# First expert routing moved into the cross attention's steps, with one scratch region per expert, and first attention staggered by one sequence

## What was changed

First attention: queries, keys and values of two sequences are kept at once, the score banks grow from two to three, and the weighted values of sequence b-1 are interleaved with the scores of sequence b, the projections of b+1 with the turned scores of b. Cross attention: the routing of a sequence starts two sequences behind, in the same steps; choices are made in groups of 2, 2, 2, 1 and 1 sequences, and the scatters go out two to a step (up to eight in the last steps). Each expert has a scratch region of 32 tiles (264 tiles of 128 KB in all, cleared in four transfers), so a slot is known from a running base; the expert stage reads the row of its tile from a table. The expert weights load beside the cross attention. The number of steps goes from 37 to 44.

```diff
-            sp.dma_start(g.slots_x.rearrange("(p r) d -> p r d", p=P),
-                         g.zero_row[:, :].unsqueeze(1).broadcast_to([P, SLOT_TILES, D])).then_inc(g.zeroed, 16)
+            for part in range(ZERO_PARTS):
+                rows = (E * EXPERT_TILES + E) // ZERO_PARTS
+                sp.dma_start(g.slots_x.rearrange("(n p r) d -> n p r d", n=ZERO_PARTS, p=P)[part],
+                             g.zero_row[:, :].unsqueeze(1).broadcast_to([P, rows, D])).then_inc(g.zeroed, 16)
...
+            for b in range(B + 1):          # first attention, TensorE
+                if b < B:
+                    scores(b, 0)
+                    scores(b, 1)
+                if b + 1 < B:
+                    norm.tensor(b + 1)
                 for t in range(TB):
+                    if b > 0:
+                        weighted(b - 1, t)
+                    if b < B and t < 2:
+                        scores(b, t + 2)
+                if b < B:
+                    shift_row(b)
+                    if b + 1 < B:
+                        query_and_key(b + 1)
+                    for t in range(TB):
+                        turned_scores(b, t)
+                        if b + 1 < B and t in (1, 2):
+                            value(b + 1, t - 1)
...
+class StreamedChoice:                       # every dependent DVE operation is a link
+    def link(self, dve, ins):
+        self.links += 1
+        ins.then_inc(self.chain, 1)
+        dve.wait_ge(self.chain, self.links)
...
+    def slots(self, dve, gr, t, n, bank):
+        dve.wait_ge(self.counted, gr + 1)
+        block = lambda u, v: bank[:, u * E:v * E].rearrange("p (t e) -> p t e", e=E)
+        self.link(dve, dve.tensor_tensor(self.POS[:, 0:n, :], block(0, n), self.by_tile(self.base[:, :], n), ALU.add))
+        dve.tensor_tensor(self.base[:, :], bank[:, n * E:(n + 1) * E], self.base[:, :], ALU.add).then_inc(self.taken, 1)
...
+        GROUPS = ((0, 2), (2, 2), (4, 2), (6, 1), (7, 1))
-        STEPS = NT + 5
+        STEPS = (B + 3) * TB
+        def routed(i, t):
+            return i // TB - 2 if i % TB == t and 0 <= i // TB - 2 < B else None
+        def chosen(i, t):
+            return [(gr, b * TB, n * TB) for gr, (b, n) in enumerate(GROUPS) if i == (b + n + 2) * TB + t]
+        def scattered_until(i):
+            done = 0
+            for s in range(i):
+                ready = sum(n * TB for b, n in GROUPS if (b + n + 2) * TB + 2 < s) * 2
+                done = min(ready, done + (2 if s < NT + TB else 2 * TB))
+            return done
...
+                if routed(i, 0) is not None:          # DVE, in each step
+                    rnorm.vector_stats(routed(i, 0))
+                if routed(i, 1) is not None:
+                    r = routed(i, 1)
+                    rnorm.vector_rows(r, free=[(sorted_[r % RROWS], r // RROWS * 16 * 2 * TB)], buf=r % RROWS)
+                for gr, t, n in chosen(i, 0):
+                    route.probabilities(dve, gr, n)
+                    route.pick(dve, 0, n)
+                for gr, t, n in chosen(i, 1):
+                    route.pick(dve, 1, n)
+                    route.shares(dve, t, n)
+                if routed(i, 3) is not None:
+                    keep_logits(routed(i, 3))
+            route.words(dve)
+            route.pack(dve)
...
+            def tile_row(i):                          # expert stage, SyncE
+                word = g.tile_rows[0:1, i:i + 1] if isinstance(i, int) else g.tile_rows[0:1, bass.ds(i, 1)]
+                return sp.value_load(word, min_val=0, max_val=E * EXPERT_TILES + E - 1)
-                sp.dma_start(xin[:, place, :], rows_x[i]).then_inc(x_in[place], 16)
+                sp.dma_start(xin[:, place, :], rows_x[tile_row(i)]).then_inc(x_in[place], 16)
```

More of the change, by code:

```diff
@@ L21 @@
 EPS = 1e-5
+E = 8
+SLOT_TILES = 72
+UNROLL = 4
+EXPERT_WORDS = SLOT_TILES // UNROLL + 1
+FIELDS = UNROLL + 2
+EXPERT_TILES = NT
+ZERO_PARTS = 4
 def after(eng, sem, count):
@@ L78, in __init__ @@
         self.rows = [sb(f"xn{i}", [P, TB, D]) for i in range(depth)]
-        self.columns = [sb(f"xnT{i}", [P, KT, S]) for i in range(depth)]
+        self.columns = columns or [sb(f"xnT{i}", [P, KT, S]) for i in range(depth)]
         self.xn, self.xnT = self.rows[0], self.columns[0]
@@ L222, in l0_attention @@
         bq2, bk2, bv = sb("bq2", [P, 1]), sb("bk2", [P, 1]), sb("bv", [P, D])
-        qhi, qlo, khl = (sb(n, [P, S], F32R) for n in ("qhi", "qlo", "khl"))
-        v1 = sb("v1", [P, TB, D + 1])
+        qhi, qlo, khl = (sb(n, [P, 2, S], F32R) for n in ("qhi", "qlo", "khl"))
+        v1 = sb("v1", [P, 2, TB, D + 1])
         negmax = sb("negmax", [P, TB])
@@ L262, in _ @@
             norm.gpsimd(0)
-            def body(b, nxt):
+            norm.gpsimd(1)
+            for b in range(B):
                 pool.wait_ge(norm.rows_done, b * TB + TB)
-                pool.tensor_tensor(g.x[:, bass.ds(b * TB, TB), :], g.x[:, bass.ds(b * TB, TB), :], norm.xn[:, :, :],
+                pool.tensor_tensor(g.x[:, b * TB:(b + 1) * TB, :], g.x[:, b * TB:(b + 1) * TB, :], norm.xn[:, :, :],
                                    ALU.add).then_inc(res_done, 1)
-                if nxt is not None:
-                    norm.gpsimd(nxt)
-            over_sequences(pool, body)
+                if b + 2 < B:
+                    norm.gpsimd(b + 2)
         @block.tensor
@@ L287, in body, with value, scores, shift_row @@
                     last.then_inc(qk_done, 1)
[L289 to L294, removed]
+            def value(b, i):
+                pe.wait_ge((q_lo, k_done)[i], b + 1)
+                for t in (2 * i, 2 * i + 1):
                     for k in range(KT):
-                        last = pe.matmul(proj[:, t // 2, (t % 2) * D:(t % 2 + 1) * D], norm.xnT[:, k, t * P:(t + 1) * P],
+                        last = pe.matmul(proj[:, i, (t % 2) * D:(t % 2 + 1) * D], norm.xnT[:, k, t * P:(t + 1) * P],
                                          wv[:, k, :], start=k == 0, stop=k == KT - 1)
[L298 to L308, removed]
+                last.then_inc(v_done, 1)
+            def scores(b, t):
+                pe.wait_ge(q_lo, b + 1)
+                pe.wait_ge(k_done, b + 1)
+                if t < 3:
+                    after(pe, exp_done, (b - 1) * TB + t + 2)
+                else:
+                    pe.wait_ge(max_done, b * TB + t - 2)
+                for n, q in enumerate((qhi, qlo)):
+                    last = pe.matmul(score[:, (8 * b + t) % 3, :], q[:, b % 2, t * P:(t + 1) * P], khl[:, b % 2, :], start=n == 0, stop=n == 1)
+                last.then_inc(s_done, 1)
+            def shift_row(b):
                 pe.wait_ge(max_done, b * TB + TB)
@@ L314, in body @@
                 last.then_inc(shift_done, 1)
-                if nxt is not None:
-                    norm.tensor(nxt)
-                for t in range(TB):
[L319 to L336, removed]
@@ L337, in _, with turned_scores @@
-            over_sequences(pe, body)
+            def turned_scores(b, t):
+                pe.wait_ge(shift_lo, b + 1)
+                if t == 3:
+                    pe.wait_ge(exp_done, b * TB + 1)
+                u, keys = (8 * b + 4 + t) % 3, khl[:, b % 2, t * P:(t + 1) * P]
+                pe.matmul(score[:, u, :], keys, qhi[:, b % 2, :], start=True, stop=False)
+                pe.matmul(score[:, u, :], keys, qlo[:, b % 2, :], start=False, stop=False)
+                pe.matmul(score[:, u, :], ones_r[:, :], shift_hl[:, :], start=False, stop=True).then_inc(st_done, 1)
@@ new lines, in weighted @@
+            def weighted(b, t):
+                pe.wait_ge(v_kept, b * 2 + 2)
+                pe.wait_ge(exp_done, b * TB + TB)
+                if t < 2:
+                    after(pe, v_kept, (b + 1) * 2 + t + 1 if b + 1 < B else 0)
+                else:
+                    pe.wait_ge(x_done, b * TB + t - 1)
+                for j in range(TB):
+                    last = pe.matmul(proj[:, t % 2, 0:D + 1], prob[:, j, t * P:(t + 1) * P], v1[:, b % 2, j, :],
+                                     start=j == 0, stop=j == TB - 1)
+                last.then_inc(o_done, 1)
@@ new lines, in _ @@
+            norm.tensor(0)
+            query_and_key(0)
+            for i in range(2):
+                value(0, i)
+            for b in range(B + 1):
[4 more added lines that the diff above has]
+                    norm.tensor(b + 1)
+                for t in range(TB):
+                    if b > 0:
[10 more added lines that the diff above has]
+                            value(b + 1, t - 1)
@@ L341, in _, with query_and_key @@
             act.wait_ge(loaded, LOADS)
-            norm.scalar(0)
[L344 to L349, removed]
+            def query_and_key(b):
+                act.wait_ge(qk_done, b * 2 + 1)
+                after(act, st_done, (b - 1) * TB)
+                act.activation(qhi[:, b % 2, :], proj[:, 0, :], ACT.Identity, bias=bq2[:, 0:1]).then_inc(q_hi, 1)
+                act.wait_ge(qk_done, b * 2 + 2)
```

(143 more changed lines are left out.)

267 lines of the change are left out of this document (176 added, 91 removed).

## The program it belongs to

```python
x = x + _L0_attn_ref(_layernorm(x), ...)        # single head, d_qk 64, softmax, + its own input
x = x + _L0_xattn_ref(_layernorm(x), ctx, ctx, mask, ...)   # 16 heads, 64 context rows
x = x + _L0_ffn_ref(_layernorm(x), ...)         # 8 experts, top 2
x = x + ...                                     # layer 1: attention, cross attention, ffn

def _L0_ffn_ref(x, router_w, router_b, w1, b1, w2, b2):
    logits = jnp.einsum('bsh,he->bse', x, router_w) + router_b
    probs = jax.nn.softmax(logits, axis=-1)
    topk_p, topk_i = jax.lax.top_k(probs, TOP_K)
    topk_p = topk_p / jnp.sum(topk_p, axis=-1, keepdims=True)
    for e in range(NUM_EXPERTS):
        w = jnp.sum(jnp.where(topk_i == e, topk_p, 0.0), axis=-1)
        h = jax.nn.relu(jnp.einsum('bsh,hf->bsf', x, w1[e]) + b1[e])
        y = jnp.einsum('bsf,fh->bsh', h, w2[e]) + b2[e]
        out = out + w[..., None] * y
```

## Baseline

| what | value |
|---|---|
| median of three runs | 2680.76 us (2679.78 to 2696.95) |
| profiled execution | 2688.81 us, span 2687.1 us |
| TensorE (PE) busy | 2288.1 us, 85% of the span |
| VectorE (DVE) busy | 1182.4 us, 44% |
| ScalarE (ACT) busy | 675.3 us, 25% |
| GpSimd (POOL) busy | 610.0 us, 23% |
| mean granted TensorE clock | 0.916 |
| DRAM written | 49.28 MB |

### Profiler output for the unedited kernel

The page is one execution under the profiler, slowest core; times in us unless marked ns, Lnnn a source line. Parts: engine busy times, 40 slices in busy tenths (PEclk is TensorE's granted clock), DMA queues, the critical chain, the costliest instruction groups (busy, mean ns, idle before and its releaser), DMA issues. The chain is left out here.

```text
span 2687.1 us, 35728 instructions
## 1 busy us (share of the span) xinstructions
PE 2288.1 (85%) x10898; PEld 1600.9 (60%) x10899; DVE 1182.4 (44%) x3373; ACT 675.3 (25%) x1301; POOL 610.0 (23%) x780
## 2 busy tenths in 40 slices
PE   5887788711999946888888878989999999999998
PEld 3555355610777734455555546776677777777776
DVE  2442798641333345666666534554322222222244
ACT  1211344200111122444444432211222212222221
POOL 1110577345000042333332220011700000000053
PEclk9998899755999976899988979978999999999999
DMA  6000000412122223333333300005411110010033
GB/s 221 0 0 20 1 1 1 173 53 86 61 64 62 65 60 85 74 80 78 82 76 72 64 18 4 5 32 201 166 37 31 33 34 31 31 35 31 26 94 98
DMA packets 122399, 160.46 MB, mean 60 GB/s; under 512 B 21106, under 2 KB 90546, under 8 KB 122034
## 3 DMA queue, kind: packets, MB, share of 16 engines
q1 hardware_dynamic: 110002, 125.53, 16.7%
q0 software_dynamic: 12288, 33.57, 3.9%
HBM read 75.68 MB, written 49.28 MB: 47 GB/s over the span
## 5 line engine op out<-in xcount | busy, mean ns | idle before, releaser
L1459 PE MATMUL e_up_ps<-e_wgu,e_xT 128*128 x1152 | 344.9, 452 | 0.0
L1565 DVE TENSOR_TENSOR e_h<-e_act_g,e_up_ps 128x344 f32<-128x344 f32 x208 | 106.7, 513 | 475.8 <-PE e_ht_ps L1466 438.5
L2049 DVE CUSTOM_DVE_ANT_0 a_s_ps<-a_s_ps,a_causal 128x512 f32<-128x512 f32 (+3 forms) x512 | 241.0, 515 | 122.8 <-PE a_s_ps L1834 121.9
L1459 PEld LDWEIGHTS e_up_ps<-e_wgu,e_xT 128*128 128x128 f32 x1152 | 218.9, 190 | 103.7
L1973 ACT ACTIVATE a_prob<-a_st_ps 128x512 f32<-128x512 f32 (+1 forms) x384 | 198.0, 523 | 302.3 <-PE a_st_ps L1851 299.7
L1492 ACT ACTIVATE e_act_g<-e_up_ps 128x344 f32<-128x344 f32 x208 | 95.2, 457 | 674.8 <-DVE e_h L1565 452.2
L1414 POOL DMA_INDIRECT e_wgu<-slots_y,slot x64 | 60.9, 952 | 657.3 <-DMA slots_y<-e_y 609.7
L1834 PE MATMUL a_s_ps<-a_ks,a_qs 68*128 68x512 f32 (+3 forms) x512 | 158.0, 376 | 59.5 <-DVE a_most L2049 46.2
L1851 PE MATMUL a_st_ps<-a_qs,a_ks 128*128 128x512 f32 (+3 forms) x512 | 188.8, 420 | 13.7 <-DMA a_qs<-a_m_lo 10.6
L1475 PE MATMUL e_y_ps<-e_wd,e_hT 128*128 x864 | 198.4, 379 | 0.0
L1740 POOL TENSOR_SCALAR_AFFINE_SELECT a_prob<-a_prob 128x256 f32<-128x256 f32 x256 | 101.1, 419 | 369.5 <-ACT a_prob L1973 369.3
(11 more groups left out here) (387 smaller groups left out, 3800.2 us busy)
## 6 DMA issues: line engine op xcount, KB each, us to landing
e_xin<-slots_x SPq DMA_DIRECT2D x144, 128.0 KB, 2.0
slots_y<-e_y SPq DMA_DIRECT2D x144, 128.0 KB, 1.7
slots_x<-zero_row SPq DMA_DIRECT2D x1, 9216.0 KB, 27.0
e_w<-in_L_ffn_w SPq DMA_DIRECT2D x16, 512.0 KB, 9.9
a_qs<-a_hi SPq DMA_DIRECT2D x32, 256.0 KB, 5.2
a_ks<-a_hi SPq DMA_DIRECT2D x32, 256.0 KB, 5.1
a_qs<-a_lo SPq DMA_DIRECT2D x32, 256.0 KB, 6.4
a_ks<-a_lo SPq DMA_DIRECT2D x32, 256.0 KB, 7.0
```

The lines of the kernel that those rows point to most:

```text
L1459: last = pe.matmul(up_ps[:, 2 * half_ + u_, 0:H], xT[:, j, k * P:(k + 1) * P], up[:, k, u_, half_ * H:(half_ + 1) * H], start=k == 0, stop ...
L1565: dve.tensor_tensor(h[:, half_ * H:(half_ + 1) * H], act_g[:, :], up_ps[:, 2 * half_ + 1, 0:H], ALU.mult).then_inc(h_kept, 1)
L2049: last = dve.tensor_tensor_reduce(s_ps[:, u % 2, off:off + cols], s_ps[:, u % 2, off:off + cols], causal[:, S - cols:], 1.0, -3.0e38, ALU. ...
```

## Measured

Change in run time: -2.8%.

The kernel after takes 2609.38 us (median of 4 runs, 2607.26 to 2613.79) against 2684.0 us (4 runs); the ratio is 0.9716, 95% interval 0.9679 to 0.9754. The profiled execution took 2610.62 us, span 2608.9 us. The total lies inside the forecast range, but the terms behind it missed: routing was overpriced by 54.5 us in the trace, and 36 us of gains in the two attentions that the forecast did not have made up for two thirds of that, by luck.

What follows compares the result with a forecast made beforehand. Routing's 165 us would hide nearly all behind the cross attention's steps, limited by VectorE work there and an unhidden tail. 2681 - 80 (routing) - 15 (first attention) = 2586 us, 80% range 2560 to 2618.

Steps and rivals of the forecast that it cites:

- The routing was priced at 80 us: Routing moved into the cross attention's steps: costs about 85 us where it cost 165, a gain near 80 us.
- 30 us more in the steps: Cross attention: steps up to the last tile stretch by about 30 us from the added routing work.
- 50 us behind them: Behind the last tile: the last sequence's unhidden chain, statistics to table and eight scatters, an estimated 50 us.
- about 7.0 us of VectorE's work in each step of the second half: Cross attention's second half: each step holds about 7.0 us of VectorE work, against 5.9 us a step before.
- The way by which the forecast saw the change fail: Routing: in-order queues and the single shared sequence bank make steps wait, 9 us each; about 2700 us; slower 0.02.
- 80 us behind the steps: Part of the failure case: the tail behind the cross attention's steps takes 80 us.
- stalled expert fetches: Part of the failure case, expert stage: the row table stalls the expert fetches; about 2700 us with the other parts.
- 33 for statistics and rows with their small operations: VectorE, cross attention: statistics and normalized rows bring 22.3 us, with their small operations an estimated 33 us.
- 30 for five groups of choices: VectorE: about 29 short dependent operations in each of five groups add another 30 us.
- The first attention was priced at 15 us: First attention: interleaving two sequences recovers about 15 of 24 us that TensorE waits for VectorE and ScalarE.
- Clearing 34 MB instead of 9: Beside the first attention: the larger clearing runs on idle DMA queues, at no cost.
- Reading the row table before each fetch: Expert stage: this reading is hidden by the prefetch.

## Review

### Why the prediction was right in its total and wrong in its terms

**Main cause of the result.** The kernel went from 2684.0 to 2609.4 us, ratio 0.9716, in the profiled pair by 78.2 us: because the 162.4 us between the cross attention's last addition to x and the experts became 57.1 us, because the first attention ended 33.7 us earlier, and because layer 1's attention, whose code is the same, took 17.4 us less. Against that the cross attention's steps grew by 78.0 us (178.3 to 256.3), so that moving the routing was worth 25.5 us in the trace. Each half of the change was also measured alone: the staggered first attention made the kernel before 0.9894 of its time, the moved routing 0.9921.

**The routing was priced at 80 us, and gave 25.5.** The two terms that the forecast named for what stays, 30 us more in the steps and 50 us behind them, add up to 80 us, though it wrote 85; the gain of 80 follows from its 85. It said that the steps would stretch by about 30 us: it put about 7.0 us of VectorE's work in each step of the second half, where a step had taken 5.9 us, as if VectorE's idle time would be filled first. This was the failed step: they stretched by 78.0, and a step held 7.1 us of VectorE's work in the mean and 1.2 us of its idle time. The same stretch, from the first to the last addition to x of the cross attention, in six kernels, one profiled execution each (up to the end of that addition, 0.4 us more than the lengths above):

| work in the steps | length, us | VectorE busy | VectorE idle | TensorE busy | TensorE clock |
|---|---|---|---|---|---|
| kernel before | 178.7 | 146.6 | 32.1 | 154.3 | 1.00 |
| after, no routing work | 180.4 | 146.9 | 33.5 | 156.1 | 0.99 |
| with statistics, rows, turns, logits | 226.6 | 194.3 | 32.3 | 182.4 | 0.94 |
| with the choices | 248.9 | 215.7 | 33.2 | 198.1 | 0.90 |
| with the scatters: the kernel after | 256.7 | 219.9 | 36.8 | 202.6 | 0.88 |
| kernel after, rows moved to ScalarE | 238.9 | 210.0 | 28.9 | 193.8 | 0.92 |

VectorE's idle time stayed at 32 to 37 us while the length grew, and so the new work went on top; TensorE's idle time grew from 24.4 to 54.1 us and GpSimd's from 51.6 to 87.4. VectorE's waits of before were in part filled (the additions to x waited 27.9 us for TensorE before and 7.6 after), but the new work brought waits of its own, 19.9 us for the logits and 3.0 us for the counts. With the normalized rows moved from VectorE to ScalarE, and nothing left out, the steps took 17.8 us less: 9.9 us of VectorE's work and 7.9 of its idle time, as the logits came sooner. So VectorE's in-order queue set the step, with the chain through the logits behind its waits. How much of these waits is owed to TensorE's lower clock was not separated; all waits of VectorE for TensorE in the steps are 30.5 us, and the clock can have lengthened the stretch only through them. The last 7.8 us, which came with the scatters, are near the spread: the same steps took 256.3 us here and 252.7 in the kernel with the moved routing alone.

The way by which the forecast saw the change fail was nearer in the steps than its own sum: in-order queues that wait on the routing chain, 9 us a step. They took 8.3 us a step (256.3 us for 31), against 5.8 before. Its other parts, 80 us behind the steps and stalled expert fetches, did not come: there were 57.1 us, and the experts took 302.0 us against 303.8.

**The size of VectorE's work was wrong too.** The forecast had 63 us in all: 33 for statistics and rows with their small operations, and 30 for five groups of choices. In the steps alone VectorE's busy time grew by 73.3 us: 47.4 came with the statistics, rows and logits, 21.4 with three groups of choices, 4.2 with the scatters. The work was taken at the durations of the separate stage, where GpSimd had no long SBUF operations beside it. Estimated from the means: 28 normalized rows at 862 instead of 407 ns are 12.7 us more, and three operations on four numbers for seven sequences, at 737 to 786 instead of some 160 ns, are 12.6 us more. Together that is about 25 of the 73.3 us. The longer durations could have been read before the change, from the steps of the kernel before, where the cross attention's own rows took 815 ns each and one of its operations on four numbers 710:

```profile
L125 DVE TENSOR_SCALAR c_xn<-x_rows,c_mean,c_rstd 128x256 f32<-128x256 f32 x20 | 15.1, 815 | 0.0
...
L97 DVE TENSOR_TENSOR c_half<-c_stats 128x4 f32<-128x4 f32 x5 | 3.5, 710 | 0.2
```

The two stretches of the time line of the kernel after show the same operations, first while GpSimd works on SBUF tensors, then while it does nothing:

```profile
464.92 0.71 DVE L104 TENSOR_TENSOR r_half<-r_stats 128x4 f32<-128x4 f32 x1
465.55 0.15 DVE L105 TENSOR_TENSOR r_half<-r_stats 128x4 f32<-128x4 f32 x1
465.63 1.01 DVE L106 TENSOR_TENSOR r_half<-r_stats 128x4 f32<-128x4 f32 x1
...
548.09 0.17 DVE L104 TENSOR_TENSOR r_half<-r_stats 128x4 f32<-128x4 f32 x1
548.17 0.16 DVE L105 TENSOR_TENSOR r_half<-r_stats 128x4 f32<-128x4 f32 x1
548.25 0.16 DVE L106 TENSOR_TENSOR r_half<-r_stats 128x4 f32<-128x4 f32 x1
```

GpSimd in the first of the two stretches of the kernel after; in the second it had nothing to do:

```profile
463.71 1.90 POOL L794 TENSOR_TENSOR e_spare<-e_spare,c_share 128x1024 f32<-128x1024 f32 x1 [1.57 <-DVE c_share L1057]
465.57 2.05 POOL L780 TENSOR_TENSOR c_kblk<-c_kT,c_head_of_row 128x512 f32<-128x512 f32 x2
```

The short operations that start at 464.92 and 465.63 us end when the GpSimd operation beside them does (the second is the first of the two of L780, about 1.0 us each); the one between them takes 0.15 us. Reductions over 1024 numbers in the same steps keep their 1209 ns (1211 before), so it is not a general slowing. The Trainium skill, page "SBUF — State Buffer", section "Who interferes with whom", says that VectorE and GpSimd share a pair of ports, which is an exclusive lock; that a VectorE operation in a two-port mode contends for it, and one with two SBUF inputs does beside a GpSimd instruction that reads SBUF; and that on this chip a reduction never does. The trace agrees in the kinds of operation that grew and did not grow.

**The stretch behind the steps was estimated at 50 us and measured 57.1.** The forecast saw a chain of the last sequence's computations with eight scatters at its end. The chain is there: without scatters the stretch was 44.7 us. But 30 scatters are left and not eight. The schedule of the change starts them behind step 18 and issues two a step up to step 35, 34 in all, which could have been counted. From 550 us on GpSimd issues the 30, 1.28 us apart, and the last ends 4.7 us after VectorE's last table operation. From there 11 us pass to the first read of the expert table; without scatters 4.4 us pass from VectorE's last operation to it. What fills these 11 us is not shown.

**The first attention was priced at 15 us, and gave 33.7.** The mechanism, filling TensorE's waits with another sequence, was right; the size of that term was off. The waits for VectorE and ScalarE in that stage fell from 26.6 to 3.0 us (a new one of 3.5 us came), and the stage's time without TensorE work fell from 55.6 to 35.2 us, by 20.3. The other 13.4 us, which the forecast did not have, are TensorE's busy time, 200.0 against 186.6 us for the same 744 matmuls. The two windows, before and after (stretch, length, busy us of TensorE, its weight loads, VectorE, ScalarE and GpSimd, clock, DMA share, GB/s):

```profile
0.00:255.50 255.50, 199.95 (x744) 128.59 (x745) 97.46 (x257) 45.33 (x66) 28.87 (x28) 0.97 0.17 58
0.00:221.80 221.80, 186.57 (x744) 127.13 (x745) 97.70 (x257) 45.34 (x66) 28.70 (x28) 0.98 0.52 181
```

Of these 13.4 us, 3.6 are the 256 weighted-value matmuls, whose mean fell from 407 to 380 ns. The rest is not explained: the times of all groups of matmuls add up to 221.8 us before and 224.1 after, so it is no shorter work but work whose records overlap more. Part may be no effect of the change, as the unstaggered stage, in the kernel with the moved routing alone, held 194.1 us of TensorE work and ended at 249.3 us. Between 60 and 220 us TensorE was busy for 157.8 of 160 us instead of 140.0. The staggered attention alone, put into the kernel before, ended at 218.2 us.

**Layer 1's attention was priced at nothing, and gave 17.4 us in the profiled pair.** Its 2724 matmuls, VectorE's 379 us and ScalarE's 263 us are the same, and TensorE's granted clock over it is 0.90 instead of 0.88. The windows of that stage, with the same columns, first of the kernel before:

```profile
962.60:1596.40 633.80, 510.89 (x2724) 304.15 (x2724) 378.98 (x1366) 263.40 (x528) 206.26 (x369) 0.88 0.32 70
```

And of the kernel after:

```profile
901.60:1518.00 616.40, 495.19 (x2724) 297.42 (x2724) 378.90 (x1366) 263.08 (x528) 206.43 (x369) 0.90 0.33 72
```

Neither half of the change alone showed this gain: 630.6 us with only the staggered attention, 633.3 with only the moved routing. That the change causes it is not shown either. Each length is of one execution, and 22 other runs of the unchanged kernel before lie between 2667.5 and 2697.0 us, with mean clocks over the program of 0.915 to 0.925 in the 18 for which they are listed; the profiled one took 2688.8 us at 0.916. Why the clock is granted differently stays open.

**Two terms held.** Clearing 34 MB instead of 9 had no visible cost, though it took four transfers of 48.9 us in the median beside the first attention: TensorE has no wait for them there, and the staggered stage ended at 221.3 and 218.4 us in two kernels with it and at 218.2 us with the smaller one. Reading the row table before each fetch did not slow the experts (302.0 against 303.8 us).

### What to carry to other kernels

When a stage is folded into the steps of a pipeline, add its work in full to the busiest in-order queue, unless a trace shows that its idle time can be filled: here the new work filled 20 us of waits and brought 23 us of its own. Count from the schedule what is left over when the steps end. Take the durations of the added operations from a stretch in which the same neighbours are at work: what was short in a stage of its own took about five times as long beside GpSimd here (737 to 786 ns against some 160), and the steps of the kernel before showed it. And compare the length and the clock of stages whose code did not change, before a whole difference is put down to the change.

### What the runs showed of the hardware that was not expected

An operation of VectorE on four numbers took 153 ns at best and up to 3361 ns in the same kernel (the small product that the version with rows on ScalarE needs), with a mean of 1173 ns in the steps. The number of elements says little about the price of such an operation while GpSimd works on SBUF.

The same layer 1 attention, with the same 2724 matmuls, took from 616.4 to 633.8 us in the profiled executions of the kernels that leave nothing out, and its length goes with the granted clock: 616.4 us at 0.90, and 626.6, 630.6, 633.3 and 633.8 us at 0.88. In the three kernels that leave scatters out, so that x holds other values there, it took 634.7 us at 0.87, 643.6 at 0.87 and 648.2 at 0.86. Its start time does not order these numbers. These are single executions. A stage that nobody touched thus moved by 17 us, as much as the moved rows took off the cross attention's steps.
